# Thirty-four 128x128 identity products added on TensorE, ahead of the first product and around two score rows

## The chip, the cores and the metric

The kernel runs on one core of a Trainium2 chip. The metric is the device time of one launch in microseconds (us), the median of the runs. TensorE is called PE here, its weight loads PEld, VectorE DVE, ScalarE ACT, GpSimd POOL and SyncE SP.

## What is computed

Sixteen graphs of 512 nodes with 128 features each go through a gated graph network of three layers and then a graph attention layer; each of the two is followed by a residual sum and a layer norm. Cut to what matters:

```python
A = (adj != 0)                                   # 16 x 512 x 512
for i in range(3):                               # three layers, one GRU cell
    m = h @ weight[i]
    aggr = einsum('bst,bsd->btd', A, m)
    h = gru_cell(aggr, h, w_ih, w_hh, b_ih, b_hh)
x = layernorm(x + h)
h = x @ W
e = leaky_relu(s1[:, :, None] + s2[:, None, :])  # s1 = h @ a1, s2 = h @ a2
att = softmax(where(adj > 0, e, -9e15), axis=1)
x = layernorm(x + elu(att @ h))
```

## The kernel before

Each engine has its own hand-written list of steps, and semaphores tie the lists together. A unit (g, k) is layer k of graph g, and its tiles are 128 features by 512 nodes. Three units of different graphs are in flight, with the attention of graph t - 3 between them. No planner orders anything: the order of the calls in each engine's function is the order on the engine.

The head. PE waits for `made_ident` (POOL has written the 128x128 identity `ident` and four small constants), then for the weights' DMA (`w_in`). `fold_weights(0)`, `(1)` and `(2)` multiply `weight[k]` into the gates' weights, in plain f32 with 384 columns (L515). `aggregate_first(s)` multiplies the node tile s by the first graph's edges (L533, split f32 with 512 columns). ACT and DVE split each folded product into a high and a low part (`fold_high` L1030, `fold_low` L1498). DVE makes the first graph's edge tiles (`make_first_edge`, L1325): tile 0, then `fold_low(0)`, then tiles 1 to 3. Behind all four tiles SP issues the load of the second graph's adjacency. `agg_part` (L909 on ACT, L1337 on DVE) splits `p_agg`, and the first unit's gates start from that.

The tail. When the last GRU unit (15, 2) is done, the attention of the last graphs remains. For a graph b the steps are: `turn_h3` (L610) turns the state, DVE adds x and takes statistics, POOL raises the variance to -1/2 (`root`), DVE scales the dot products (`scale_dots` L1410), PE spreads a score row over the partitions in four transposes against `ident` (`spread_s1`, L639), ACT applies the leaky ReLU (`leaky` L972), DVE masks, ACT exponentiates (`exp_tile` L978), DVE inverts the sums, POOL or DVE divides x1 (L399, L1454 for graph 15), PE multiplies (`attend`, L648, four f32 products with 512 columns; `attend_half`, L658, for graph 15), ACT keeps yT (`keep_yT` L983, L998), and PE multiplies by W (`times_w`, L674; L666 for graph 15). On ACT the order at the end is `exp_tile(15, 0)`, `exp_tile(15, 1)`, `keep_yT(14)`, `exp_tile(15, 2)`, `exp_tile(15, 3)`.

PSUM has eight banks: `p_agg`, `p_hn`, `p_r`, `p_z`, `p_in0`, `p_in1`, `p_nat`, `p_gat`. `p_z` is first used by `hidden_z(0, 0)` and again at the very end by graph 15; `p_in0` and `p_in1` serve the gates of the GRU units alone, the last being (15, 2), whose state `turn_h3(15)` waits for.

Of the kernel before, what the change touches and what calls it, by code (L numbers as in the profile page):

```python
# [6 lines left out]
def gnn_gat_kernel(nc, x, x_T, adj, adj_T, weights, cols_in, out):  # L7
# [4 lines left out]
    B, P, NT, D = x.shape  # L12
# [24 lines left out]
    with ctx:  # L37
        def sb(name, shape, dt=f32):
            return ctx.enter_context(nc.sbuf_tensor(name, shape, dt))

        def bank(name):
            return ctx.enter_context(nc.psum_tensor(name, [P, N], f32))
# [6 lines left out]
        ident = sb("ident", [P, P])  # L49
# [65 lines left out]
        def attention(b):  # L115
            return sets[b % 2]
# [4 lines left out]
        p_z = bank("p_z")  # L121
        p_in = [bank("p_in0"), bank("p_in1")]
# [10 lines left out]
        def gat_bank(b):  # L133
            return p_hn if b == B - 1 else p_gat
# [366 lines left out]
        def _(pe):  # L501
            def split_product(dst, w_hi, w_lo, r_hi, r_lo, start, stop):
                nc.tensor.matmul(dst, w_lo, r_hi, start=start, stop=False)  # L503
                nc.tensor.matmul(dst, w_hi, r_lo, start=False, stop=False)  # L504
                return nc.tensor.matmul(dst, w_hi, r_hi, start=False, stop=stop)  # L505

            def cols_of(hi, lo, gate):
                return hi[:, gate * D:(gate + 1) * D], lo[:, gate * D:(gate + 1) * D]

            def fold_weights(k):  # L510
                if k == 0:
                    pe.wait_ge(w_in, 16)
                if k == 2:
                    pe.wait_ge(wc_lo_made, 1)
                nc.tensor.matmul(FOLD_BANK[k][:, 0:GATES * D], w_all[:, W0 + k * D:W0 + (k + 1) * D],  # L515
                                 w_all[:, WIH:WIH + GATES * D], start=True, stop=True).then_inc(folded, 1)
# [49 lines left out]
            def hidden(dst, gate, g, stop):  # L566
                return split_product(dst[:, :], *cols_of(whh_hi, whh_lo, gate), hT_hi[g % RING][:, :],
                                     hT_lo[g % RING][:, :], True, stop)
# [19 lines left out]
            def message(dst, gate, g, k, start):  # L588
                pe.wait_ge(agg_hi_made, PLACE[g, k] + 1)
                pe.wait_ge(agg_lo_made, PLACE[g, k] + 1)  # L590
                if g == 0:
                    pe.wait_ge(wc_hi_made, k + 1)
                    pe.wait_ge(wc_lo_made, k + 1)
                return split_product(dst[:, :], *cols_of(wc_hi[:, k, :], wc_lo[:, k, :], gate), agg_hi[:, :],
                                     agg_lo[:, :], start, True)
# [32 lines left out]
            def turn_h3(b):  # L628
                pe.wait_ge(h_made, PLACE[b, 2] + 1)
                nat_free(b, 2)  # L630
                turn(p_nat, hT[b % RING][1]).then_inc(h3_turned, 1)

            def spread_s1(b):
                g = attention(b)
                pe.wait_ge(s12_made, b + 1)
                if 1 <= b < B - 1:
                    pe.wait_ge(elu_made, b)
                for s in range(NT):
                    last = nc.tensor.transpose(gat_bank(b)[:, s * P:(s + 1) * P],  # L639
                                               g.s12[:, 0, s:s + 1].broadcast_to([P, P]), ident[:, :])  # L640
                last.then_inc(s1_spread, 1)

            def attend(b):
                g = attention(b)
                pe.wait_ge(div_made, b + 1)
                pe.wait_ge(exp_done, NT * b + NT)
                for j in range(NT):
                    last = nc.tensor.matmul(gat_bank(b)[:, :], g.x1_div[:, j, :], g.prob[:, j, :],  # L648
                                            start=(j == 0), stop=(j == NT - 1))
                last.then_inc(att_done, 1)  # L650
# [19 lines left out]
            def times_w(b):  # L670
                g = attention(b)
                pe.wait_ge(yT_kept, b + 1)
                for s in range(NT):
                    last = nc.tensor.matmul(gat_bank(b)[:, s * D:(s + 1) * D], g.yT[:, s * P:(s + 1) * P],  # L674
                                            w_all[:, GW:GW + D], start=True, stop=True)
                last.then_inc(gat_done, 1)

            pe.wait_ge(made_ident, 5)
            fold_weights(0)
            fold_weights(1)  # L680
            aggregate_first(0)
# [186 lines left out]
            attend(13)  # L868
            turn_h3(15)
            times_w(13)  # L870
            spread_s1(14)
            spread_s1(15)
            attend(14)
            times_w(14)
# [956 lines left out]
```

## Time and profile before

| | us |
|---|---|
| median of 3 runs | 432.93 |
| lowest and highest | 432.57, 433.97 |
| the profiled execution, its own time | 432.42 |
| its span, first to last instruction | 430.5 |
| PE busy | 400.2 (93%) |
| DVE busy | 383.3 (89%) |
| ACT busy | 358.2 (83%) |
| POOL busy | 224.5 (52%) |

The span leaves 1.92 us of the profiled execution's time outside it. The mean granted TensorE clock over the span is 0.983 of full speed. Of the chain of work that ended last, 85% is PE, 6% DVE and 3% ACT. An f32 product shows as two records of the profile, each with a weight load of its own; a transpose and a split (fp32r) product show as one.

### The profile page before, as it was taken

To read this page: it belongs to the slowest core of one execution; us is meant where nothing else is said; L and a number is where in the kernel's file an instruction comes from. 1 tells how busy PE (TensorE), PEld (TensorE's weight loads), DVE (VectorE), ACT (ScalarE), POOL (GpSimd) and SP (SyncE) were. 2 spreads that over 40 slices of the span, in tenths; PEclk is the share of its full clock that TensorE was granted. 3 is DMA by queue.
4 is the path that set the end of the run, shared out by engine and by line. 5 is a ranking of instruction groups with operands and counts; after the bars stand their busy time and mean duration, and the time that the engine had idled before them with its cause. 6 is when DMAs were issued, how large, how long until landed. Compare 5 with 4: busy or idle time off the path is not lost.

```text
span 430.5 us, 6585 instructions
## 1 busy us (share of the span) xinstructions
PE 400.2 (93%) x1778; PEld 302.1 (70%) x1778; DVE 383.3 (89%) x855; ACT 358.2 (83%) x711; POOL 224.5 (52%) x250
## 2 busy tenths in 40 slices
PE   2999999999999999999999999999999999899372
PEld 1677777777878687787878687787878777675242
DVE  1668999999999999999999999999999989989854
ACT  2556689798989899898989899898989759888885
POOL 1315172619375572919375572919375462644454
PEclk9999999999999999999999999999999999999687
DMA  8453313516052341616052241616053204020002
GB/s 254 165 233 113 158 30 124 215 49 246 25 198 97 100 179 40 244 51 244 26 206 88 104 168 47 245 50 245 26 200 117 93 19 160 1 97 2 25 1 97
DMA packets 15011, 51.47 MB, mean 120 GB/s; under 512 B 1792, under 2 KB 2304, under 8 KB 11008
## 3 DMA queue, kind: packets, MB, share of 16 engines
q1 hardware_dynamic: 14400, 50.34, 33.5%
q10 hardware_dynamic: 576, 0.73, 0.5%
q8 instruction: 15, 0.25, 0.2%
q14 instruction: 20, 0.16, 0.1%
HBM read 46.86 MB, written 4.19 MB: 119 GB/s over the span
## 4 chain that ended last, share of the span: by engine, by line
PE 85%; DVE 6%; ACT 3%; issue 3%; DMA 1%; POOL 1%; DVEq 0%; ACTq 0%; POOLq 0%
PE p_agg L551 19%; PE p_gat L648 11%; PE p_r L503 5%; PE p_z L503 5%; PE p_z L505 5%; PE p_z L504 5%; PE p_r L504 5%; PE p_r L505 5%; PE p_nat L610 5%; PE p_gat L674 3%; PE p_in L503 2%; PE p_in L504 2%; PE p_in L505 2%; PE p_hn L503 2%; PE p_hn L505 2%
## 5 line engine op out<-in xcount | busy, mean ns | idle before, releaser
L551 PE MATMUL p_agg<-edge,nat_lo 128*128 128x512 f32 x188 | 75.5, 402 | 1.0 <-DVE edge L1332 1.0
L551 PE MATMUL p_agg<-edge,nat_hi 128*128 128x512 f32 x188 | 73.7, 392 | 0.0
L399 POOL TENSOR_TENSOR x_div<-x,inv_sum 128x512 f32<-128x512 f32 x15 | 15.6, 1041 | 108.3 <-DVE inv_sum L1432 108.3
L424 POOL TENSOR_TENSOR hT_lo<-hT,hT_hi 128x512 fp32r<-128x512 f32 x32 | 42.9, 1341 | 39.9 <-ACT hT_hi L939 39.9
L648 PE MATMUL p_gat<-prob,x_div 128*128 128x512 f32 x120 | 55.5, 606 | 1.5 <-POOL x_div L399 1.5
L1426 DVE CUSTOM_DVE_ANT_0 prob<-prob,off 128x512 f32<-128x512 f32 x64 | 52.6, 830 | 0.1
L978 ACT ACTIVATE prob<-prob,neg_max 128x512 f32<-128x512 f32 x64 | 46.0, 724 | 1.5 <-DVE neg_max L1426 1.5
L935 ACT ACTIVATE p_in<-p_in,cols 128x512 f32<-128x512 f32 x48 | 31.9, 665 | 13.7 <-DVE p_in L1350 13.5
L389 POOL TENSOR_TENSOR prod<-y,wa_mid 128x1024 f32<-128x1024 f32 x15 | 35.9, 2393 | 13.9 <-DVE y L1383 13.9
L551 PEld LDWEIGHTS p_agg<-edge,nat_lo 128*128 128x128 f32 x188 | 35.3, 188 | 9.8 <-issue 2.3
L648 PEld LDWEIGHTS p_gat<-prob,x_div 128*128 128x128 f32 x120 | 23.2, 195 | 25.6 <-issue 22.4
L1343 DVE SCALAR_TENSOR_TENSOR t<-p_r,hn 128x512 f32<-128x512 f32 x48 | 33.0, 688 | 9.1 <-ACT p_r L922 9.0
L551 PEld LDWEIGHTS p_agg<-edge,nat_hi 128*128 128x128 f32 x188 | 35.4, 188 | 7.6 <-issue 0.2
L909 ACT ACTIVATE agg_hi<-p_agg 128x512 fp32r<-128x512 f32 x48 | 28.8, 599 | 13.8 <-PE p_agg L551 11.7
L922 ACT ACTIVATE p_r<-p_r,half_b 128x512 f32<-128x512 f32 x48 | 31.8, 662 | 9.7 <-PE p_r L505 9.5
L972 ACT ACTIVATE prob<-p_gat,s 128x512 f32<-128x512 f32 x60 | 38.7, 682 | 0.2 <-PE p_gat L639 0.2
L361 POOL TENSOR_TENSOR rstd<-var_eps,minus_half 128x4 f32<-128x4 f32 x31 | 37.8, 1220 | 0.0
L1337 DVE TENSOR_TENSOR agg_lo<-p_agg,agg_hi 128x512 fp32r<-128x512 f32 x48 | 32.9, 686 | 4.3 <-ACT agg_hi L909 4.3
L917 ACT ACTIVATE hn<-p_hn,half_b 128x512 f32<-128x512 f32 x48 | 33.1, 689 | 4.2 <-PE p_hn L505 2.3
L419 POOL TENSOR_TENSOR hT_lo<-hT,hT_hi 128x512 fp32r<-128x512 f32 x16 | 32.6, 2037 | 6.1 <-ACT hT_hi L900 6.1
L1350 DVE TENSOR_TENSOR p_in<-p_in,t 128x512 f32<-128x512 f32 x48 | 33.3, 695 | 1.5 <-DVE t L1343 0.4
L1357 DVE TENSOR_TENSOR p_in<-hT,p_in 128x512 f32<-128x512 f32 x48 | 32.9, 685 | 1.6 <-ACT p_in L935 1.5
(136 smaller groups left out, 1130.7 us busy)
## 6 DMA issues: line engine op xcount, KB each, us to landing
adjT_in<-in_adjT SPq DMA_DIRECT2D x16, 1024.0 KB, 5.5
adj_in<-in_adj SPq DMA_DIRECT2D x15, 1024.0 KB, 4.8
x_nat<-in_x SPq DMA_DIRECT2D x16, 256.0 KB, 2.6
hT<-in_xT SPq DMA_DIRECT2D x16, 256.0 KB, 2.6
x_res<-in_x SPq DMA_DIRECT2D x16, 256.0 KB, 5.1
out<-out_nat SPq DMA_DIRECT2D x15, 256.0 KB, 4.1
adj_in<-in_adj SPq DMA_DIRECT2D x4, 256.0 KB, 6.9
w_all<-in_weights ACTq DMA_DIRECT2D x1, 384.0 KB, 6.4
```

Of the source, the lines that this page charges most:

```text
L361: nc.gpsimd.tensor_tensor(g.rstd[:, which, :], g.var_eps[:, which, :], minus_half[:, :], ALU.pow)\
L389: nc.gpsimd.tensor_tensor(g.prod[:, :, :, :], g.y1[:, :, :].rearrange("p (o s) d -> p o s d", o=1).broadcast_to([P, 2, NT, D]), wa_mid[:, ...
L424: nc.gpsimd.tensor_tensor(hT_lo[g % RING][:, :], hT[g % RING][(k + 1) % 2][:, :], hT_hi[g % RING][:, :].bitcast(f32), ALU.subtract).then_i ...
L503: nc.tensor.matmul(dst, w_lo, r_hi, start=start, stop=False)
L504: nc.tensor.matmul(dst, w_hi, r_lo, start=False, stop=False)
L505: return nc.tensor.matmul(dst, w_hi, r_hi, start=False, stop=stop)
L551: last = nc.tensor.matmul(p_agg[:, :], part[g % RING][:, s * D:(s + 1) * D], edge[g % RING][:, s, :], start=(s == 0 and part is nat_lo), s ...
L648: last = nc.tensor.matmul(gat_bank(b)[:, :], g.x1_div[:, j, :], g.prob[:, j, :], start=(j == 0), stop=(j == NT - 1))
L972: nc.scalar.activation(g.prob[:, j, :], gat_bank(b)[:, :], ACT.Prelu, bias=g.s12[:, 1, j:j + 1], alpha=ALPHA)\
L978: nc.scalar.activation(g.prob[:, j, :], g.prob[:, j, :], ACT.Exp, bias=g.neg_max[:, j:j + 1], scale=-1.0, accum_out=g.col_sum[:, j:j + 1]) ...
L1350: nc.vector.tensor_tensor(n[:, :], n[:, :], t1[:, :], ALU.add).then_inc(t2_made, 1)
L1426: nc.vector.tensor_tensor_reduce(g.prob[:, j, :], g.prob[:, j, :], g.off[:, j, :], -1.0, 3e38, ALU.add, ALU.min, g.neg_max[:, j:j + 1]).th ...
```

## The change

A helper `spin(dst, count)` issues `count` products `ident` times `ident` of 128 columns in f32 into the first 128 columns of a bank. Nobody reads what they write, they raise no semaphore, and the next product into those columns starts afresh. There are three calls: 12 products into `p_z` behind the wait for `made_ident`, ahead of `fold_weights(0)`; 7 into `p_in0` behind `times_w(13)`, ahead of `spread_s1(14)`; 15 into `p_in1` behind `spread_s1(14)`, ahead of `spread_s1(15)`. The lists of the other engines are as before.

```diff
+            def spin(dst, count):
+
+                for _ in range(count):
+                    nc.tensor.matmul(dst[:, 0:P], ident[:, :], ident[:, :], start=True, stop=True)
...
             pe.wait_ge(made_ident, 5)
+            spin(p_z, 12)
             fold_weights(0)
...
             times_w(13)
+            spin(p_in[0], 7)
             spread_s1(14)
+            spin(p_in[1], 15)
             spread_s1(15)
             attend(14)
```

The order on PE at the start of the program, before:

```order
0 L500 UNCONDITIONAL_BRANCH
1 L515 MATMUL p_gat<-w_all 128x384
2 L515 MATMUL p_nat<-w_all 128x384
3 L533 MATMUL p_agg<-edge0,nat_lo0 128x512
4 L533 MATMUL p_agg<-edge0,nat_hi0 128x512
5 L515 MATMUL p_gat<-w_all 128x384
```

and of the changed kernel (its line numbers are five higher from here on):

```order
0 L500 UNCONDITIONAL_BRANCH
1 L510 MATMUL p_z<-ident 128x128 x12
2 L520 MATMUL p_gat<-w_all 128x384
3 L520 MATMUL p_nat<-w_all 128x384
4 L538 MATMUL p_agg<-edge0,nat_lo0 128x512
```

Twelve products now stand where PE only waited for the weights. The order on PE behind the last GRU unit, before:

```order
1341 L610 MATMUL p_nat<-ident,hT31 128x128 x4
1342 L674 MATMUL p_gat<-w_all,yT_1 128x128 x4
1343 L639 MATMUL p_gat<-ident,s12_0 128x128 x4
1344 L639 MATMUL p_hn<-ident,s12_1 128x128 x4
1345 L648 MATMUL p_gat<-prob_0,x1_div_0 128x512 x4
1346 L674 MATMUL p_gat<-w_all,yT_0 128x128 x4
```

and of the changed kernel (`s12_0` is graph 14's, `s12_1` graph 15's):

```order
1342 L615 MATMUL p_nat<-ident,hT31 128x128 x4
1343 L679 MATMUL p_gat<-w_all,yT_1 128x128 x4
1344 L510 MATMUL p_in0<-ident 128x128 x7
1345 L644 MATMUL p_gat<-ident,s12_0 128x128 x4
1346 L510 MATMUL p_in1<-ident 128x128 x15
1347 L644 MATMUL p_hn<-ident,s12_1 128x128 x4
1348 L653 MATMUL p_gat<-prob_0,x1_div_0 128x512 x4
```

Seven products stand ahead of graph 14's row and fifteen between the two rows; nothing is added between graph 15's row and `attend(14)`.

## Rows read from the trace of the kernel before

**Rows 1.** The page: busy tenths of PE, granted clock, in 40 slices.

```profile
PE   2999999999999999999999999999999999899372
PEclk9999999999999999999999999999999999999687
```

**Rows 2.** Chain of waits, the first 24 us: start us, us, what.

```profile
7.74 1.62 PE p_gat L515 x2
...
14.38 0.61 ACT agg_hi L909
...
19.75 1.23 DVE edge L1332
...
21.22 2.06 PE p_agg L551 x8
```

**Rows 3.** Timeline of POOL, the first 32 us: start, us, instruction [idle before].

```profile
1.48 0.10 POOL L350 MEMSET eps<- 128x4 f32 x1
...
10.78 1.50 POOL L419 TENSOR_TENSOR hT_lo<-hT,hT_hi 128x512 fp32r<-128x512 f32 x1 [4.51 <-ACT hT_hi L900]
```

**Rows 4.** Timeline of PE, the first 25 us.

```profile
10.86 0.63 PE L533 MATMUL p_agg<-edge,nat_hi 128*128 128x512 f32 x1
...
13.95 0.39 PE L533 MATMUL p_agg<-edge,nat_hi 128*128 128x512 f32 x1
```

**Rows 5.** Timeline of ACT, the first 32 us.

```profile
9.40 0.49 ACT L1030 ACTIVATE wc_hi<-p_gat 128x384 fp32r<-128x384 f32 x1 [4.55 <-PE p_gat L515]
10.07 0.63 ACT L900 ACTIVATE hT_hi<-hT 128x512 fp32r<-128x512 f32 x1 [0.18 <-DMA hT<-in_xT]
```

**Rows 6.** The first edges on DVE (L1325): duration ns min/median/max, first and last start.

```profile
L1325 DVE TENSOR_SCALAR edge<-adj_in x4: 417/424/1499, 7.2 to 11.1; 128x512 fp32r<-128x512 int32 x4
```

**Rows 7.** DMA issues of `adj_in` at 3.44 and at 12.59 us: KB, us to landing.

```profile
adj_in<-in_adj SPq DMA_DIRECT2D x1, 256.0 KB, 7.3
...
adj_in<-in_adj SPq DMA_DIRECT2D x1, 1024.0 KB, 4.8
```

**Rows 8.** Timeline of PE, 375 to 431 us.

```profile
398.69 1.06 PE L674 MATMUL p_gat<-w_all,yT 128*128 128x128 f32 x8
401.91 0.84 PE L639 MATMUL p_gat<-ident,s 128*128 128x128 f32 x4 [2.16 <-DVE elu L1438]
406.74 1.11 PE L639 MATMUL p_hn<-ident,s 128*128 128x128 f32 x4 [3.99 <-DVE s L1410]
409.39 5.18 PE L648 MATMUL p_gat<-prob,x_div 128*128 128x512 f32 x8 [1.54 <-POOL x_div L399]
415.26 1.16 PE L674 MATMUL p_gat<-w_all,yT 128*128 128x128 f32 x8 [0.69 <-ACT yT L983]
417.60 1.99 PE L658 MATMUL p_hn<-prob,x_div 128*128 128x256 f32 x8 [1.18 <-DVE x_div L1454]
```

**Rows 9.** Stretches of the tail: us, busy (x records) PE, PEld, DVE, ACT, POOL, clock.

```profile
402.00:403.00 1.00, 0.75 (x4) 0.34 (x4) 1.00 (x11) 0.79 (x3) 0.00 (x0) 0.58 0.00 0
...
412.00:413.00 1.00, 1.00 (x3) 0.53 (x2) 1.00 (x6) 1.00 (x3) 0.86 (x3) 0.80 0.00 0
...
417.00:418.00 1.00, 0.40 (x2) 0.38 (x3) 0.76 (x2) 0.97 (x3) 0.00 (x0) 1.00 0.00 0
```

**Rows 10.** Timeline of PE, 375 to 431 us: an `attend` at full clock.

```profile
394.21 3.60 PE L648 MATMUL p_gat<-prob,x_div 128*128 128x512 f32 x8
```

**Rows 11.** Timeline of ACT, 395 to 431 us.

```profile
409.61 2.38 ACT L972 ACTIVATE prob<-p_hn,s 128x512 f32<-128x512 f32 x4
...
413.21 0.20 ACT L978 ACTIVATION_READ_ACCUMULATOR prob<-prob,neg_max 128x1 f32 x1
414.61 0.60 ACT L983 ACTIVATE yT<-p_gat 128x512 f32<-128x512 f32 x1 [1.21 <-PE p_gat L648]
```

**Rows 12.** Chain of waits, 390 to 431 us.

```profile
415.21 1.41 ACT prob L978 x4
```

**Rows 13.** Weight loads of the tail (PEld), 397 to 426 us.

```profile
410.41 0.34 PEld L648 LDWEIGHTS p_gat<-prob,x_div 128*128 128x128 f32 x1 [0.52 <-issue]
```

## The prediction

> **What bounds the kernel now.** I read the slices of the page first, then the chain of waits at both ends, then PE's timeline there. In the slices PE is busy nine tenths in all but the first and a few of the last, and the granted clock reads 9 except in the last three [rows 1]; the chain is 85% PE. So between the ends there is nothing for idle-time products to fill, and the change can act at two places alone.
>
> The head. PE sits idle until the weights land and the first product starts at 7.74 us [rows 2]. From there its records are long: the `p_agg` record at 10.86 takes 0.63 us and hands over to the next after 0.43, where the one at 13.95 takes 0.39 and such records follow each other every 0.23 us [rows 4]. The granted clock reads 1.00 for both, so here the column doesn't tell; the lengths do, and they are those of 1.2 GHz up to about 13.0 us and of 2.4 GHz behind. (The Trainium skill, TensorE: Matmul & The Clock Gate, Part 1, says that the half rate is the default and activity releases it; the row lengths agree, the clock column of the first slices doesn't.) PE worked without a gap for 5.3 us before the rise. The chain goes through this slow stretch: products until `agg_hi` can start at 14.38, the first unit's gates on ACT and DVE, the second graph's edges at 19.75, and the aggregation at 21.22 [rows 2].
>
> The tail. After `times_w(13)` PE has only the two score rows between long gaps: 2.16 us, 3.99 us and 1.54 us [rows 8]. The clock falls to 0.50 about 0.16 us into the stretch from 402 to 403 (mean 0.58) and returns about 0.4 us into the one from 412 to 413 (mean 0.80) [rows 9]. `attend(14)` runs from 409.39 and takes 5.18 us [rows 8]; the same work at full clock takes 3.60 [rows 10]. ACT waits 1.21 us for it, with `keep_yT(14)` ahead of the last two exponentials in its list [rows 11], and these, the division and graph 15's product make the chain [rows 12].
>
> **The head, worked out.** `ident` is complete at 1.58 us [rows 3], so the 12 products start at about 1.6. Their price: `times_w` issues four f32 products of the same shape in 1.06 us at full clock [rows 8], 0.27 each with the last one's end counted, and some 0.23 if that is spread over more. At half clock twice that, 0.46 to 0.53. Twelve cost 5.5 to 6.4 us and end at 7.1 to 8.0, or earlier if the clock rises under way. The cover is the wait for the weights to 7.74 [rows 2]; the worst end would lay 0.3 us on the path. I take 0.46, since loads and products overlap in a long row of them: nothing on the path.
>
> What a high clock from 7.74 gives: `fold_weights(0)` takes 1.62 [rows 2], half of it 0.8, so `wc_hi` starts at about 8.6, not 9.40 [rows 5]. `fold_low(0)` and edge tiles 1 and 2 move up by 0.8. The third tile, the last, is another matter: its data landed at 3.44 + 7.3 = 10.74 [rows 7], and it took 1499 ns where the others took some 420 [rows 6], beside a POOL subtraction from 10.78 to 12.28 [rows 3]. It started at 11.06 and now can start at 10.74: either it gets in first and ends at 11.2, or it meets the same POOL step and ends near 12.5 as now. Then `aggregate_first(3)` at full clock ends at 11.9 or at 13.0. On ACT, `high_xT(0)` can't start before its data at 10.07 [rows 5]; behind it stand two folded products, `whh_hi` and `high_xT(1)`, of 0.4 to 0.6 us each, so ACT is free for `agg_hi` at about 12.55. So `agg_hi` starts at 12.55 or 13.2 in place of 14.38 [rows 2]: a gain of 1.85 or 1.2. I take the middle, **1.5 us**. What follows is a chain of gates up to the edges at 19.75, and the load that these edges need was in at 12.59 + 4.8 = 17.4 us [rows 7], 2.3 us early; loads are released by steps that move up as well. Behind 21.22 PE is the bound, so the gain stays.
>
> **The tail, worked out.** The 7 products cost 1.6 to 1.9 us from 399.75 and end by 401.6, inside the 2.16 us gap. They would keep the clock up for the row at 401.91. The 15 cost 3.4 to 4.0 us at full clock, from about 402.5 to 405.9 or 406.5; the row of graph 15 starts at 406.74 [rows 8], and even that isn't urgent, since ACT takes it up at 409.61 [rows 11], 1.8 us after it ends. Nothing on the path, if the clock is high. A faster row 14 gives nothing either: DVE's own list holds the first mask.
>
> With `attend(14)` at 3.60 it would end 1.58 us earlier, at 413.0. ACT is done with the second exponential at 413.4 [rows 11], so `keep_yT(14)` moves from 414.61 to 413.4: **1.2 us**, and with it the exponentials that the chain goes through [rows 12]. The last 0.4 us find ACT as the next bound.
>
> What the 15 don't cover: from their end to 406.74 PE is idle for 0.2 to 0.8 us, then come four transposes, then 2.0 us idle until `attend(14)`. The clock fell in this trace behind a gap of 2.16 us; it held over 0.69 and 1.18 us with `times_w(14)` between [rows 8, 9]. The new gap lies near the first kind in length, but follows 3.5 us of work. The trace can't settle it. I take it that the clock holds somewhat more often than not.
>
> **Sum.** 432.42 - 1.5 - 1.2 = 429.7 for the profiled execution. Its own time lies 0.51 under the median of 432.93, and below the lowest timed run, 432.57. An execution with a high clock at both ends loses one cause of spread, so I add about half of the 0.5: **430.0 us**. The other cases stand on the same base of 432.7.
>
> **The rivals.**
>
> A (forecast, 0.42): both places gain, 430.0; with the head's 1.2 to 1.85 it is 429.6 to 430.3.
>
> B (0.27): the head gains, the clock falls before or in `attend(14)`. For it speaks the 2.0 us gap that nothing fills. Then `attend` is as slow as now: 432.7 - 1.5 = 431.2, 430.8 to 431.7 with the head's bounds. A variant ends there too: `attend(14)` is fast, but PE then idles from 413.0 to about 416.4 with only `times_w` in it, and the clock falls for graph 15's halves. PE's part of that chain is about 5 us, starting with 1.99 [rows 8]; at half clock for some 3 us it loses 1.5, more than the 1.2. (The Trainium skill, TensorE: Matmul & The Clock Gate, Part 4, says that transposes don't count as busy for the clock. By that rule the transposes of graph 15's row hold nothing up, the gap before `attend(14)` is one of 2.9 to 3.5 us, and B is what happens. No row here isolates it.)
>
> C (0.10): the tail gains, the head doesn't, because the clock falls back in the 0.6 us and more between the twelfth product and 7.74, or wasn't up: 431.5.
>
> D (0.12): neither place changes its clock long enough, and all 34 are hidden: 432.7.
>
> E (0.09), slower: identity products of 128 columns don't hold the clock, and so run at half of it in front of graph 15's row. From 402.75, 15 x 0.46 = 6.9 us end at 409.6, the row at 410.7, and `attend(14)`, next in PE's list, starts at about 410.8 in place of 409.39: 1.4 us later and as slow as now, straight into the chain; 432.7 + 1.4 = 434.1. If at half clock each record also has to wait for its 0.34 us weight load [rows 13], a product costs 0.68, the 15 end at 413.0 and the 12 at 9.8: up to 439. The point from which it decides is 0.37 us per product: 15 of them then end at 408.3, and the row's 1.1 us [rows 8] reach 409.39. Against it: these are ordinary f32 products, back to back, as are those ahead of 13.0 us that preceded the rise.
>
> **How the numbers follow.** A measurement of this kernel tells about 0.3%, 1.3 us, from no change, so faster means under 431.6 and slower over 434.2. Faster: A 0.42, most of B 0.25, half of C 0.05 and a little: 0.73. Same: the rest of B and C, D and the near end of E: 0.21. Slower: 0.06. The range of 8 in 10 leaves out E and most of D: from 429.2 (A with the larger head gain on the profiled base, and a little) to 432.2.
>
> **What would show it.** Head: PE busy from 1.6 us; the first `p_gat` pair in about 0.8 us, not 1.62; `agg_hi` at 12.5 to 13.2; the aggregation of rows 2 at 19.4 to 20.0, not 21.22. Tail, counted from `times_w(13)`: the clock at 1.00 through both rows; `attend(14)` at 3.6 us; ACT's wait in front of `keep_yT(14)` gone or nearly. E would show as 15 products of 0.46 us and `spread_s1(15)` ending later than ACT asks for it. I am wrong in the head if the first products are still long, and in the tail if `attend(14)` is over 4.5 us or graph 15's halves grow.

## The result and the profile after

| | before | with the 34 products |
|---|---|---|
| median, us | 432.74 (5 runs) | 430.85 (5 runs) |
| lowest and highest, us | 432.45, 433.97 | 430.29, 431.04 |
| ratio to before | | 0.9949, 95% interval 0.9932 to 0.9965 |
| the profiled execution, us | 432.42 | 430.88 |
| its span, us | 430.5 | 429.0 |

The kernel is faster by 0.5%, 1.9 us by the medians and 1.54 us between the two profiled executions. The forecast was 430.0, in a range from 429.2 to 432.2, so sign and range hold. But its likeliest case, A, is not what the profile shows: that is B, the head alone, whose own bounds (430.8 to 431.7) hold the median too.

The slices of PE and of the granted clock, in answer to [rows 1]:

```profile
PE   7899999999999999999999999999999999899772
PEclk9999999999999999999999999999999999999988
```

PE's timeline at the start, in answer to [rows 2, 4] (start us, us, line, operation, records, and in brackets the idle time before and what ended it):

```profile
1.65 4.85 PE L510 MATMUL p_z<-ident 128*128 128x128 f32 x24 [1.65 <-POOL eps L350]
7.25 0.91 PE L520 MATMUL p_gat<-w_all 128*128 128x384 f32 x2 [0.75 <-DMA w_all<-in_weights]
...
11.72 0.50 PE L538 MATMUL p_agg<-edge,nat_lo 128*128 128x512 f32 x1 [0.55 <-DVE edge L1333]
...
13.28 0.50 PE L503 MATMUL p_r<-hT_hi,whh_lo 128*128 128x512 f32 x1 [0.82 <-DVE whh_lo L1511]
...
19.66 0.47 PE L556 MATMUL p_agg<-edge,nat_lo 128*128 128x512 f32 x1 [0.52 <-DVE edge L1340]
```

The twelve take 4.85 us and end before the weights are there. The first folded product takes 0.91 us where it took 1.62, so the high clock is there when the weights come, and the aggregation that stood at 21.22 starts at 19.66: 1.56 us earlier. PE also starts on the weights 0.49 us sooner in this execution (7.25 against 7.74), but ACT and DVE show that nothing hangs on that:

```profile
10.60 0.63 ACT L908 ACTIVATE hT_hi<-hT 128x512 fp32r<-128x512 f32 x1 [1.91 <-DMA hT<-in_xT]
...
12.81 0.59 ACT L917 ACTIVATE agg_hi<-p_agg 128x512 fp32r<-128x512 f32 x1
```

```profile
11.24 0.43 DVE L1333 TENSOR_SCALAR edge<-adj_in 128x512 fp32r<-128x512 int32 x1 [1.17 <-DMA adj_in<-in_adj]
...
12.11 1.11 DVE L1511 TENSOR_TENSOR whh_lo<-w_all,whh_hi 128x384 fp32r<-128x384 f32 x1
```

ACT now waits 1.91 us for the first graph's x, and DVE 1.17 us for the fourth edge tile. The chain of waits no longer begins with the weights and PE's folded products, but with that tile's load (landed at 11.22) and DVE's steps behind it. Lines of it, up to ACT's first bias step `hn`, and below them the same step of before:

```profile
12.20 1.04 DVE whh_lo L1511
...
13.28 0.50 PE p_r L503
...
14.98 0.69 ACT hn L925
```

```profile
16.54 0.69 ACT hn L917
```

The head is bound by loads and DVE, no longer by TensorE. Its length also differs between executions without any edit: the aggregation starts at 20.56 to 21.22 in the four traces of this study that have no group in the head, and at 19.22 to 19.69 in the nine that have 12 products or 24 transposes. The difference of the means is 1.5 us; a single pair can give 0.9 to 2.0.

PE's timeline in the tail, in answer to [rows 8]:

```profile
398.05 1.73 PE L510 MATMUL p_in<-ident 128*128 128x128 f32 x14
400.38 0.62 PE L644 MATMUL p_gat<-ident,s 128*128 128x128 f32 x4 [0.60 <-DVE elu L1446]
400.83 3.51 PE L510 MATMUL p_in<-ident 128*128 128x128 f32 x30
405.21 0.65 PE L644 MATMUL p_hn<-ident,s 128*128 128x128 f32 x4 [0.86 <-DVE s L1418]
407.65 5.40 PE L653 MATMUL p_gat<-prob,x_div 128*128 128x512 f32 x8 [1.79 <-POOL x_div L399]
...
416.08 1.99 PE L663 MATMUL p_hn<-prob,x_div 128*128 128x256 f32 x8 [1.19 <-DVE x_div L1462]
```

and the granted clock there (the number behind the five engines' busy times), in answer to [rows 9]:

```profile
407.00:408.00 1.00, 0.35 (x1) 0.30 (x2) 1.00 (x3) 1.00 (x4) 1.00 (x2) 1.00 0.03 8
408.00:409.00 1.00, 1.00 (x3) 0.41 (x2) 0.86 (x2) 1.00 (x3) 1.00 (x3) 0.72 0.00 0
409.00:411.00 2.00, 2.00 (x3) 0.77 (x3) 2.00 (x11) 2.00 (x5) 1.86 (x2) 0.50 0.00 0
```

Both groups hide in their gaps, and both score rows are short (0.62 and 0.65 us, against 0.84 and 1.11). The clock stays high through the 1.79 us gap and falls at 408.44, when `attend(14)` has run for 0.8 us; that product takes 5.40 us, longer than the 5.18 of before. From the aggregation in the head to `attend(13)` the two executions run alike: 373.01 us after (392.67 - 19.66), 372.99 before (394.21 - 21.22). In this pair of traces the whole 1.5 us is the head's.

### The profile page after: what moved, and what is told of

Its sections match the earlier page's. It is cut to its first block, busy times and chain, and to the rows that moved or that the text cites. A ratio compares the mean times of both kernels' runs of the same rounds, so it can differ in the third digit from the quotient of the medians.

```text
span 429.0 us, 6720 instructions
## 1 busy us (share of the span) xinstructions
PE 407.5 (95%) x1846; PEld 309.7 (72%) x1846; DVE 383.0 (89%) x855; ACT 358.1 (83%) x711; POOL 224.8 (52%) x250
## 4 chain that ended last, share of the span: by engine, by line
PE 84%; DVE 6%; ACT 3%; issue 3%; DMA 2%; POOL 1%; SPq 1%; DVEq 0%; POOLq 0%
PE p_agg L556 20%; PE p_gat L653 11%; PE p_r L503 5%; PE p_z L505 5%; PE p_z L503 5%; PE p_r L504 5%; PE p_r L505 5%; PE p_z L504 5%; PE p_nat L615 5%; PE p_gat L679 3%; PE p_in L503 2%; PE p_hn L503 2%; PE p_in L504 2%; PE p_in L505 2%; PE p_hn L505 2%
## 5 line engine op out<-in xcount | busy, mean ns | idle before, releaser
L917 ACT ACTIVATE agg_hi<-p_agg 128x512 fp32r<-128x512 f32 x48 | 28.8, 600 | 13.2 <-PE p_agg L556 11.7
```

## The experiments

The theory from these traces, H: the gain is the head's, and the tail's 22 do nothing as long as the last gap is open. The rival, T: the tail's products help in executions other than the profiled one. The times below are medians, and ratios are to the kernel before, timed on the same chip. For the first four kernels its median was 433.21 us (431.67 to 434.69).

**The 12 alone.** `- spin(p_in[0], 7)`, `- spin(p_in[1], 15)`.

> The 12 products ahead of the first product alone; the 7 and the 15 are gone. Theory H (all of the gain is the head's, since the clock fell in attend(14) in spite of the 22): median as with all 34, 430.9 us, 0.995 of before; aggregation behind the second graph's edges at about 19.7, as with all 34. Rival T (the tail's products give something in most executions, only not in the profiled one): 431.4 to 431.9, 0.5 to 1 us slower than all 34.

Measured: 432.49 us (430.53 to 433.97), ratio 0.998 (0.9964 to 0.9997). The head does what it did with all 34: the aggregation starts at 19.49. But the gain had shrunk to 0.2%, and neither theory says why. Its trace does. PE's start of `message_n(15, 1)` behind its longest wait, and the clock from 372 us on:

```profile
371.44 0.47 PE L503 MATMUL p_in<-agg_hi,wc_lo 128*128 128x512 f32 x1 [1.93 <-DVE agg_lo L1343]
```

```profile
372.00:373.00 1.00, 1.00 (x5) 0.81 (x4) 1.00 (x2) 0.92 (x3) 0.94 (x1) 0.75 0.00 0
373.00:374.00 1.00, 1.00 (x7) 0.80 (x5) 1.00 (x1) 0.87 (x2) 0.73 (x2) 0.50 0.00 0
...
375.00:376.00 1.00, 1.00 (x3) 0.61 (x2) 0.31 (x1) 0.38 (x1) 0.31 (x1) 0.55 0.81 147
```

Here is a third place at which the clock falls, in the middle of dense work: behind a wait of 1.93 us that is in every trace of this study in which nothing fills it (1.92 in that of before, where the clock held). From this product to `attend(13)` it takes 22.61 us (371.44 to 394.05), against 21.02 in the trace before and 21.01 with all 34. A fall there costs 1.6 us. And `attend(14)` took 5.89 us, 0.7 more than before, because the low clock there lasts to 413.5, not 412.4. Eight of the twelve single times lie at 432.2 or over and the other four at 430.5 to 431.4, a step of that size, and the mean granted clock that the record has for each execution goes with it: 0.976 to 0.980 for the eight, 0.983 or 0.984 for the four.

**The 22 alone.** `- spin(p_z, 12)`.

> The 7 and the 15 products of the tail alone; the 12 of the head are gone. Theory H: as before, 432.7, ratio 0.999 to 1.001, first folded product 1.62 us long, the clock at 0.50 somewhere between 408 and 413. Rival T: 431.5 to 432.2, ratio 0.996 to 0.999.

Measured: 432.94 us (431.76 to 433.5), ratio 0.9987 (0.9974 to 1.0001). The profiled execution, 432.25, is instructive:

```profile
7.60 1.62 PE L520 MATMUL p_gat<-w_all 128*128 128x384 f32 x2 [7.60 <-DMA w_all<-in_weights]
...
410.22 3.70 PE L653 MATMUL p_gat<-prob,x_div 128*128 128x512 f32 x8 [1.78 <-POOL x_div L399]
```

The first folded product is as slow as before (the aggregation starts at 20.56 all the same), but in the tail the clock holds over the same 1.78 us gap and `attend(14)` takes 3.70 us. So theory H is too strong: the 22 do give the forecast gain in some executions, though a fall near 372 us (1.6 us) ate it in this one. The clock's answer to one gap is not the same from one execution to the next.

**Eight more in the last gap.** `+ spin(p_in[0], 8)` between `spread_s1(15)` and `attend(14)`.

> All 34 as they are, and 8 more into p_in0 between spread_s1(15) and attend(14), which fills 1.9 of the 2.0 us gap that the clock fell behind. Theory G (that gap alone keeps the tail from its gain): attend(14) in 3.6 us, ACT's wait ahead of keep_yT(14) gone, 1.2 us less than with all 34: 429.6. Rival F (the clock then falls in the idle time behind attend(14), in front of graph 15's halves): attend(14) fast, but L663 over 2.5 us for four products, and 430.5 to 431.5. Rival L (the 8 push attend(14) back): it starts over 0.3 us later, counted from spread_s1(15).

Measured: 430.81 us (430.59 to 432.21), ratio 0.9951 (0.9934 to 0.9967), no better than the 34. The profile is of the slowest of these executions:

```profile
406.83 1.95 PE L510 MATMUL p_in<-ident 128*128 128x128 f32 x16
408.77 3.70 PE L653 MATMUL p_gat<-prob,x_div 128*128 128x512 f32 x8
413.56 1.16 PE L679 MATMUL p_gat<-w_all,yT 128*128 128x128 f32 x8 [1.08 <-ACT yT L992]
415.90 3.47 PE L663 MATMUL p_hn<-prob,x_div 128*128 128x256 f32 x8 [1.19 <-DVE x_div L1463]
```

```profile
417.00:418.00 1.00, 1.00 (x4) 0.78 (x3) 0.00 (x0) 0.60 (x2) 0.27 (x1) 0.50 0.00 0
```

The eight don't push `attend(14)` back (it starts 2.43 us behind the score row, and 2.44 with the 34), and it is fast. The clock then falls behind it, in front of graph 15's first half, which takes 3.47 us, not 1.99. That is rival F, a fourth place, and the variant that the prediction had under B. A fall near 372 us is in this trace too.

**24 transposes in the head.** `nc.tensor.transpose(dst[:, 0:P], ident, ident)` 24 times for the 12 products, the tail's groups gone.

> The head's 12 products replaced by 24 transposes of ident, which have one record each and so about the same number of records (24) in the same place; the tail's products are gone. Theory K (anything that streams through TensorE lifts the clock): first folded product in about 0.9 us, 430.9. Rival X (transposes don't count for the clock, as the Trainium skill, TensorE: Matmul & The Clock Gate, Part 4, says): first folded product 1.6 us, 432.7, as before.

```profile
1.65 5.38 PE L510 MATMUL p_z<-ident 128*128 128x128 f32 x24 [1.65 <-POOL eps L350]
7.56 0.91 PE L520 MATMUL p_gat<-w_all 128*128 128x384 f32 x2 [0.53 <-DMA w_all<-in_weights]
```

Measured: 432.69 us (430.81 to 433.77), ratio 0.9979 (0.9963 to 0.9995), the same as the 12 products alone. The first folded product takes 0.91 us: transposes lift the clock as well as products do. By the page's rule (the Trainium skill, TensorE: Matmul & The Clock Gate, Part 4: transposes don't count as busy) it would have taken 1.62; the measurement decides against it here. Of the 12 single times, 4 lie at 430.8 to 431.1 and 8 at 432.5 or over, as with the head's products alone.

The new theory, P: an execution of this kernel passes several places at which the clock may fall (the head, where it begins low; the wait ahead of `message_n(15, 1)`; the gaps in front of `attend(14)` and in front of graph 15's first half). Each fall costs 1 to 2 us, and which of them happen differs from execution to execution. Between 20 and 400 us, no trace of this study shows a clock under 1.00 at any other place than behind that wait. The rival, Q: all 34 together do more than their parts. For the next four the kernel before stood at 433.28 us (432.15 to 434.36).

**The changed kernel again.**

> The changed kernel unaltered, beside the others on one chip. So far: 0.9949 of before; 12 products alone 0.998; 22 alone 0.9987; a fall of the clock near 372 us, behind the 1.92 us wait ahead of message_n(13, 2), stood in the traces of those two and not in that of all 34. Theory P (the clock falls or holds at four gaps by where the gap lies in each execution; each fall costs 1 to 2 us, and no two executions need agree): here too single times spread by 1.5 to 3 us, median 430.9 to 432.0, ratio 0.995 to 0.9975, and the 0.9949 was partly luck. Rival Q (all 34 together do more than their parts): 0.995 again, with a spread under 1 us.

Measured: 430.77 us (428.96 to 432.33), ratio 0.994 (0.9921 to 0.996). The spread of 3.4 us is theory P's, the ratio is rival Q's. Over both measurements the 15 single times fall into three steps with their mean granted clock: 0.994 for the three at 428.96 to 429.57, 0.990 to 0.992 for the nine at 430.29 to 431.07, 0.987 or 0.988 for the three at 431.99 to 432.33. That is what none, one and two falls of some 1.3 to 1.6 us each would give; the two profiled executions, at 0.994 and 0.992, show none and one. The profiled execution took 429.57 us and is case A as forecast. PE, and ACT's step behind it:

```profile
405.21 0.65 PE L644 MATMUL p_hn<-ident,s 128*128 128x128 f32 x4 [0.87 <-DVE s L1418]
407.64 3.70 PE L653 MATMUL p_gat<-prob,x_div 128*128 128x512 f32 x8 [1.78 <-POOL x_div L399]
```

```profile
411.78 0.59 ACT L991 ACTIVATE yT<-p_gat 128x512 f32<-128x512 f32 x1
```

From the score row to `keep_yT(14)` it is 6.57 us here, and 7.87 before (406.74 to 414.61): 1.3 us gained, and ACT no longer waits. The same program, with the same 1.8 us gap, keeps its clock in this execution (up to 422 us, behind the last product) and loses it in the one of the first section.

**Seven more, at the wrong place.** `+ spin(gate_bank(13, 2), 7)` ahead of `message_n(13, 2)`.

> All 34, and 7 more in the 1.92 us that PE waits ahead of message_n(13, 2), into the bank that this product then starts afresh. Theory P: no execution has a clock under 1.00 between 20 and 400 us any more, and the median is 0.3 to 1 us under that of the 34. Rival Q: as the 34 alone, within 0.2 us. If 7 are too many (1.64 us for 1.92), message_n starts later and it is slower by up to 0.3 us.

I had taken the long wait for that of unit (13, 2); it belongs to (15, 1). PE doesn't wait where the seven stood:

```profile
344.15 1.72 PE L510 MATMUL p_in<-ident 128*128 128x128 f32 x14
...
372.03 0.47 PE L503 MATMUL p_in<-agg_hi,wc_lo 128*128 128x512 f32 x1 [1.93 <-DVE agg_lo L1347]
```

Measured: 431.31 us (430.68 to 431.57), ratio 0.9948 (0.9935 to 0.9962). It tells nothing of the fall, but prices an uncovered group, in one trace of each: from the head's aggregation (19.36) to `message_n(15, 1)` it took 352.67 us, against 351.98 in the run above it (19.68 to 371.66). Of the group's 1.7 us, 0.7 was still there 28 us later.

**All gaps, with the same mistake.** As the two above, plus 8 in front of `attend(14)`, 2 in front of `times_w(14)` and 4 behind it.

> Every gap that a fall stood behind is filled: the 34; 7 ahead of message_n(13, 2); 8 between spread_s1(15) and attend(14); 2 between attend(14) and times_w(14); 4 between times_w(14) and attend_half(0). Theory P: the clock at 1.00 from the first product to attend_half(1), attend(14) in 3.6 and the first half in 2.0 us, span near 427.5, median 429.3 to 429.9, ratio near 0.992, spread under 1 us. Rival: the extra products push the products behind them back and take the gain away again: 430.5 or more with a clock of 1.00.

```profile
372.00 0.65 PE L503 MATMUL p_in<-agg_hi,wc_lo 128*128 128x512 f32 x1 [1.93 <-DVE agg_lo L1350]
```

Measured: 430.75 us (429.77 to 431.53), ratio 0.9935 (0.9917 to 0.9953). The record of 0.65 us shows the low clock behind the wait that was left open; from 376 us to the last product the clock is full. Neither expectation was met, because the kernel was not the one that it spoke of.

**24 products in the head.** `spin(p_z, 24)`, no others.

> 24 products ahead of the first product in place of 12, the tail's 22 gone: what an oversized group costs. By the trace of the 12 (4.85 us for 12, the last of them at the high clock) another 12 take 12 x 0.234 = 2.8 us and end at about 9.2, 2 us behind the weights' landing. Theory: first folded product at 9.2 to 9.6, aggregation behind the second graph's edges at 20.0 to 21.0 against 19.7 with 12 and 21.2 with none, so the gain is smaller, not lost, since other loads (fourth edge tile 11.2, first hT 10.6) end later than the first product anyway. Rival: all of the 2 us come on top, 21.7.

```profile
1.64 8.17 PE L510 MATMUL p_z<-ident 128*128 128x128 f32 x48 [1.64 <-POOL eps L350]
9.65 0.81 PE L520 MATMUL p_gat<-w_all 128*128 128x384 f32 x2
...
21.79 0.47 PE L556 MATMUL p_agg<-edge,nat_lo 128*128 128x512 f32 x1 [0.51 <-DVE edge L1338]
```

Measured: 433.09 us (432.52 to 434.27), ratio 1.000 (0.9987 to 1.0013). The first product comes 2.4 us later than in the changed kernel, and the aggregation 2.1 us later, 0.6 us later than in the trace before with no group at all. My expectation of 20 to 21 fell and its rival held: the loads behind the first product hid next to nothing. An oversized group gives back all of the gain.

The last four were timed beside a kernel before of 433.13 us (432.13 to 434.47).

**All 34 and seven ahead of `message_n(15, 1)`.**

```diff
             hidden_z(15, 1)
+            pe.wait_ge(h_made, PLACE[15, 1] - 1)
+            spin(gate_bank(15, 1), 7)
             message_n(15, 1)
```

> All 34 and 7 more in the 1.93 us that PE waits ahead of message_n(15, 1) (the 7 of the run before that stood ahead of message_n(13, 2), where PE doesn't wait). Theory P (falls of the clock at four gaps, by where each lies in an execution): no clock under 1.00 between 20 and 400 us, and single times lose the part of their spread that this fall makes, 1.2 to 1.6 us: median 430.0 to 430.5, highest under 431.6. Rival Q (the fall near 372 us doesn't depend on that wait): the fall stands in some profile still, spread as with the 34.

```profile
369.38 1.72 PE L510 MATMUL p_in<-ident 128*128 128x128 f32 x14
371.47 0.47 PE L503 MATMUL p_in<-agg_hi,wc_lo 128*128 128x512 f32 x1 [0.37 <-DVE agg_lo L1347]
```

Measured: 429.95 us (429.39 to 431.85), ratio 0.993 (0.9909 to 0.9952). The median is 0.05 us under what theory P expects; one single time, 431.85, lies over its bound. The gap is down from 1.93 to 0.37 us and the product behind it starts 351.97 us after the head's aggregation, as with the 34, so the seven cost nothing. The tail's places are still open in this one, though in the profiled execution the clock held there as well (`attend(14)` 3.70 us).

**Every gap.** The same, and 8 in front of `attend(14)`, 2 in front of `times_w(14)`, 4 behind it: 55 products.

> Every gap that a fall stood behind, this time with the right wait: 12 in the head, 7 ahead of message_n(15, 1), 7, 15 and 8 around the score rows, 2 and 4 around times_w(14). Theory P: full clock from the first product to the last half, span 427.6 to 428.2, median 429.2 to 429.9, spread under 1 us, ratio 0.990 to 0.992. Rival: the median stays at 430.7 as in the version with the misplaced 7.

```profile
405.38 1.95 PE L510 MATMUL p_in<-ident 128*128 128x128 f32 x16
407.32 3.70 PE L653 MATMUL p_gat<-prob,x_div 128*128 128x512 f32 x8
...
414.44 1.99 PE L663 MATMUL p_hn<-prob,x_div 128*128 128x256 f32 x8 [0.29 <-DVE x_div L1467]
```

```profile
368.00:374.00 6.00, 5.64 (x35) 4.75 (x34) 6.00 (x10) 4.27 (x10) 2.60 (x3) 1.00 0.00 0
...
404.00:408.00 4.00, 3.14 (x23) 2.69 (x23) 2.80 (x13) 3.73 (x11) 3.75 (x5) 1.00 0.01 2
408.00:412.00 4.00, 3.46 (x12) 1.60 (x10) 3.15 (x13) 4.00 (x10) 3.86 (x7) 1.00 0.00 0
412.00:416.00 4.00, 3.62 (x23) 3.27 (x24) 1.56 (x3) 3.97 (x11) 0.65 (x2) 1.00 0.00 0
```

Measured: 429.37 us, ratio 0.9914 (0.9896 to 0.9932), with all single times between 429.27 and 429.76. Median and spread are as theory P forecasts them; the clock is 1.00 from 20 us to behind the last product. The spread is 0.5 us, against 2.5 for six executions with the tail's gaps open. Alone it proves little, as five executions of the 34 had a spread of 0.75 in the first measurement. The mean granted clock says more: 0.995 to 0.997 in all five (what is missing to 1 is the low clock behind the last product), and at most 0.994 in the 15 executions of the 34. This version has the lowest median of the study. That it beats the 34 rests on that and on the ratios, 0.9914 here and 0.994 or 0.9949 there, whose intervals touch or overlap slightly; from the version above, at 0.993, its interval doesn't part it.

**The wait's seven alone**, none elsewhere.

> The kernel before with the 7 products ahead of message_n(15, 1) alone, none in the head or in the tail: what the fall near 372 us is worth by itself. Theory P: in about half of the executions of before it costs 1.2 to 1.6 us, so 0.4 to 1 us less than before, 0.9975 to 0.999. Rival Q: 1.000.

Measured: 432.52 us (431.82 to 434.13), ratio 0.999 (0.9976 to 1.0004). Its size is in theory P's bounds, and no change lies in the interval too: unclear by time. By the clock it is clear that a fall is gone: 16 of the 23 executions of the kernel before beside it have a mean of 0.979 or 0.980, and none of these twelve has (0.981 to 0.985). In its trace the clock holds at 372 us, and falls in the tail as before:

```profile
409.33 5.13 PE L653 MATMUL p_gat<-prob,x_div 128*128 128x512 f32 x8 [1.59 <-POOL x_div L399]
```

**The last gap's eight alone**, with nothing ahead of them.

> The kernel before with 8 products between spread_s1(15) and attend(14) alone: products issued at the low clock, in front of work that waits. Theory of the forecast's case E: at half clock 8 x 0.46 = 3.7 us, from about 407.5 to 411.2, so attend(14) starts 1.8 us later, with the clock up earlier during it; 433.3 to 434.5, 0.5 to 1 us slower than before. Rival: the eight lift the clock early enough for attend(14) to make it up: 432.5 to 433.3.

```profile
408.98 3.21 PE L510 MATMUL p_in<-ident 128*128 128x128 f32 x16
412.03 3.60 PE L653 MATMUL p_gat<-prob,x_div 128*128 128x512 f32 x8
```

Measured: 433.48 us (432.66 to 435.83), ratio 1.0011 (0.9995 to 1.0028): no change that can be told. The eight run at half clock until the last of them, 0.40 us each, and `attend(14)` starts 1.3 us later than it would (4.0 us behind the score row, which starts at 408.07, against 2.65 before), but at full clock. The two nearly cancel: a group behind a fall moves the slow stretch, it doesn't remove it. By their spans the ten executions are even 0.4 us shorter than the kernel before (430.8 against 431.2 in the median). But 2.06 to 3.05 us of their times lie outside the span, where it is 1.8 to 2.1 in every other execution of the study. No profile shows what happens there, and why this kernel has more of it stays open.

## Why the prediction was right, and where not

**The head, as worked out.** Forecast: the twelve take 5.5 to 6.4 us and end by 8.0; `agg_hi` at 12.55 to 13.2; a gain of 1.5, between 1.2 and 1.85. Measured: 4.85 us, since the clock rises while they run (5.49 in the trace with the 12 alone); `agg_hi` at 12.81; 1.56 us. The path was another, and that the sum came out so well is in part luck. The fourth edge tile's data landed at 11.22, 0.5 later than in the trace before. The tile started at 11.24, just ahead of the POOL step (11.30 to 12.80), and took 0.43 us, not 1499 ns. `whh_lo` started inside that step and took 1.11 us against 0.54 before, and the next product waited 0.82 us for it. That product, and not `agg_hi`, is in the chain of the trace after: `hn` starts behind `p_hn` (14.96), while DVE's bias constants, which it waited for before and which stand behind `agg_hi` and `agg_lo`, were ready at 14.87. So the two paths ended within 0.1 us of each other, and the gain by `agg_hi` (14.38 to 12.81, 1.57 us) and the measured one agree. That the POOL step is what stretches these DVE steps is read from overlaps; no run moved it. That the gain then stays, since PE is the bound, was right as well, to 0.02 us up to `attend(13)` in this pair. Against the four traces without a group, the gain is 1.5 us by the means.

**The price of a product.** Forecast 0.23 to 0.27 us at full clock, 0.46 to 0.53 at half. Measured 0.234 (3.51 us for 15), and 0.40 to 0.46 in the head, the rise of the clock among them. Both groups in the tail ended inside their gaps, as forecast.

**The tail: the mechanism right, the likeliest case not what the median shows.** When the clock holds, the forecast 1.2 us is what comes: 1.3 by the second trace of the changed kernel, whose 429.57 us stands beside the 429.7 of the sum. The step that failed is "I take it that the clock holds somewhat more often than not". In one trace of the changed kernel it held, in the other not (with the same 22 in other kernels it held in two traces and fell in one); of its 15 single times only 3 are below 430, and the medians, 430.85 and 430.77, lie between A's 430.0 and B's 431.2. The prediction treated this as one yes or no for the kernel. It is a draw in each execution, and a median of such draws lies between the cases. That the median is 0.85 us over the forecast and still inside the range says nothing for case A: B alone would have given it as well.

**What the prediction left out.** It read the chip's fall of clock as a matter of the two ends, because the trace before had none between. The 1.92 us wait ahead of `message_n(15, 1)` was in that trace for all to see, nearly as long as the 2.16 us gap that it named as the cause of the first fall. With one execution in hand the clock's good luck there looked like a property of the kernel. It was the rarer case: of the 73 executions of the kernel before that were timed beside the experiments, 23 have a mean granted clock of 0.983 or 0.984, as the profiled one has, and 50 have 0.979 or 0.980. By the traces that place is worth 1.6 us in the executions that it hits, as much as the whole edit in the head.

**Case E** did not happen: the clock was high for the 15. The eight alone came nearest to it: they ran at half clock in front of `attend(14)`, and the ratio is 1.0011, at most 1.0028; its 1.4 us for fifteen at half clock was not tried. **Case D**'s mechanism shows in the 24: the gain of the clock and the price of the group cancel.

**What stays open.** Why the 12 alone and the 22 alone came out at 0.2% and 0.1%, with a fall near 372 us in their profiles, and the 34 at 0.5 and 0.6%, isn't settled, and rival Q isn't excluded. More falls than in the kernel before don't explain the 12 alone: 8 of its 12 executions have a mean clock of 0.980 or less, and 20 of the 29 of the kernel before beside it. Among those with the higher clock the 12 gain 1.6 us on the mean (430.93 against 432.53), as worked out; among the others only 0.7 (432.81 against 433.50). The longer low stretch in `attend(14)`, 5.89 and 5.84 us in the two traces with a group in the head alone and a fall near 372 us, would account for most of that, but no execution of the kernel before with the lower clock has a trace. Up to 398 us the 12 alone and the 34 are the same program. By the steps, 8 of the 12 executions there have a fall beside the one of the tail; of the 15 here, three have two falls and nine have one, and the mean doesn't tell where that one is. Nothing in the study steers where in an execution a fall comes.

## What to carry to other kernels

Look for every idle stretch of TensorE of about 1.8 us or more, also inside dense work, and for shorter ones with little work between them (1.08 and 1.19 us around `times_w(14)` had a fall behind them with the eight more). Treat each as a draw for the clock, even if it held in the trace at hand; filling one alone may measure as nothing while the others still vary, as the 22 alone and the seven alone did. Fill a gap to just short of what waits behind it, with products that write where the next one starts afresh: at 0.23 us each they cost nothing under cover, but 2 us too many in the head took the whole gain. Read the single times together with the mean granted clock of each execution, and not the median alone: together they show how many falls an execution had, where one profile shows a single draw.

## What was not expected of the hardware

The clock's answer to the same gap isn't repeatable: behind the 15 products, 1.78 us in front of `attend(14)` kept it in three traces and 1.79 us lost it in two, with the fall up to 0.8 us into the product; 1.92 to 1.93 us ahead of `message_n(15, 1)`, left open, kept it in five traces and lost it in six; filled, it kept it in all three. Transposes of f32 lifted it like products. And the column of the granted clock reads 1.00 in the first microseconds, where a product of 0.91 us took 1.62: there the length of a known product has to be read in its place.
